# Causal attention with ALiBi in quads of heads: a slot table, the output turned by another route, and the mask of single diagonal pieces moved to VectorE

## The edit

- The order of the slots among the units comes from a table (`SLOTS`) instead of a formula; six slots of the first quad run ahead of the loop instead of four, and the row transposes have fixed places.
- A slot that holds one diagonal piece (8 of the 19 of a quad) gets no mask matmuls. VectorE adds a causal tile from SBUF and takes the maximum in one `tensor_tensor_reduce`, instead of a `tensor_reduce`. The three slots with several diagonal pieces keep their mask matmuls.
- The turned output is no longer a slot of VectorE. Its two halves each take one bank of the ring, at units 6 and 11 (the table's 12th position being 0 to 11); ScalarE copies them to SBUF, VectorE takes one reciprocal of 128 x 32, and GpSimd multiplies.
- The semaphores of the two banks of a slot or pair become one, raised by the last matmul.
- The 16 DMAs of a quad's load go in four parts, each after the one before has landed; part of the first hand-over is reordered.

The diff, cut to its core:

```diff
-HEAD = 4
-TURN_R, NRED = 18, NMAX + 1
+HEAD = 6
...
+SLOTS = [(1, 1), (0, 1), (1, 1), (0, 1), (1, 1), (0, 2), (1, 1), (0, 2), (0, 1), (1, 1), (1, 1), (0, 0)]
...
-ROWS_U = [after_slot(slot_of_end(end) + 2) for end in (END0, END1)]
+ROWS_U = [2, 9]
+TURN_U = [6, 11]
+NORM_U = 4
+INV_R = 3
...
     def places():
-    for u in range(NU):
+    for u in range(NU + 1):
+        if u in TURN_U:
+            turn_at[TURN_U.index(u)], owner[at] = at, ("exp", n_exp)
+            at, n_exp = at + 1, n_exp + 1
...
     # Turner.scalar: the wait for the store moves behind the first copy
-        act.wait_ge(self.qk_store[par], (n >> 1) * 32 + self.STORE0)
...
+        act.wait_ge(self.qk_store[par], (n >> 1) * 32 + self.STORE0)
         act.activation(self.part[0][par][:, :, :], self.full[par][:, :, :], ACT.Copy).then_inc(self.qk_hi, 1)
...
     # QuadLoads.load
+                if base is not None and (t, g) != (1, 0):
+                    sp.wait_ge(self.loaded[s], base + 16 * (len(TERMS) + 1) * (2 * (1 - t) + g))
+                    sp.sem_inc(self.part_seen, 1)
                 sp.dma_start(tile[r0:r0 + N_ALIBI, :, :].bitcast(F32), ...
...
+                pool.affine_select(out=causal[:, :], in_=causal[:, :], compare_op=ALU.is_ge, fill=MASKED, base=CW - P,
+                                   pattern=[[-1, CW]], channel_multiplier=1).then_inc(causal_set, 1)
...
     # attend_stage, sync
+                for k in range(2):
+                    turner.sync(sp, *turner.last_pair(k))
                 quad_in.load(sp, 1, 1, qT[1], kT[1])
-                for k in range(turner.UP):
+                for k in range(2, turner.UP):
                     turner.sync(sp, *turner.last_pair(k))
...
     # gpsimd, at unit NORM_U of the next quad
+                def normalise(at, before):
+                    pool.wait_ge(inv_done, before + 1)
+                    pool.sem_inc(unit_seen, 1)
+                    dst = attn[:, bass.ds(at, 1), :, :].rearrange("p a b (h d) -> p (a b) h d", h=QH)
+                    o = oq[:, :, :].rearrange("p c (b h x) -> p (c b) h x", b=4, h=QH)
+                    pool.tensor_tensor(dst, o[:, :, :, 0:HD], inv[:, :, :].unsqueeze(3).broadcast_to([P, 2 * 4, QH, HD]),
+                                       ALU.mult).then_inc(normed, 1)
...
     # scalar
+                        act.activation(oq[:, c, :], ring[TURN_AT[c] % RING], ACT.Copy).then_inc(exp_done, 1)
...
     # tensor, maxima_slot
-                                           kT[s][rows, p, kc * CW:kc * CW + w], start=not several, stop=not diag or several and x == n - 1)
-                            if x == n - 1 and (several or not diag):
-                                mm.then_inc(red_out[g], 1)
-                    if diag and not several:
-                        for j in range(2):
-                            for g in range(2):
-                                mm = mask(j, g, banks[g][:, w - P:w], P, False, j == 1)
-                                if j == 1:
-                                    mm.then_inc(red_out[g], 1)
+                                           kT[s][rows, p, kc * CW:kc * CW + w], start=not several, stop=x == n - 1)
+                    mm.then_inc(red_out, 1)
...
     # vector, maxima
+                    v.wait_ge(red_out, slot + 1)
+                    one_diag = n == 1 and kc == qb // 4
+                    if one_diag:
+                        v.sem_inc(slot_seen, 1)
                     for g in range(2):
-                        v.wait_ge(red_out[g], slot + 1)
                         src = banks[g][:, 0:n * w]
+                        if one_diag:
+                            v.tensor_tensor_reduce(src, src, causal[:, CW - w:CW], 1.0, MASKED, ALU.add, ALU.max,
+                                                   top[:, g, p, e:e + 1]).then_inc(red_done, 1)
+                            continue
...
-                def normalise(n, slot, banks):
-                    for c in range(2):
-                        v.wait_ge(red_out[c], slot + 1)
-                        o = banks[c].rearrange("p (b h x) -> p b h x", b=4, h=QH)
-                        v.reciprocal(inv[:, 4 * c:4 * c + 4, :], o[:, :, :, HD]).then_inc(inv_done, 1)
-                        v.wait_ge(inv_done, 2 * n + c + 1)
-                        dst = attn[:, bass.ds(n, 1), 4 * c:4 * c + 4, :].rearrange("p a b (h d) -> p (a b) h d", h=QH)
-                        v.tensor_tensor(dst, o[:, :, :, 0:HD], inv[:, 4 * c:4 * c + 4, :].unsqueeze(3).broadcast_to([P, 4, QH, HD]),
-                                        ALU.mult).then_inc(red_done, 1)
+                def invert(upto):
+                    v.wait_ge(exp_done, upto)
+                    o = oq[:, :, :].rearrange("p c (b h x) -> p (c b) h x", b=4, h=QH)
+                    v.reciprocal(inv[:, :, :], o[:, :, :, HD]).then_inc(inv_done, 1)
```

More of the change, by code:

```diff
@@ L94, in piece_cols, with rows_quad @@
     return min(CW, P * (qb + 1) - CW * kc)
-HEAD = 4
-TURN_R, NRED = 18, NMAX + 1
+HEAD = 6
 FIRST, LAST = QUADS, 0
 def slot_at(r):
-    i = HEAD + r - (r > TURN_R)
-    return 1 + i // NMAX, i % NMAX
+    return 1 + (HEAD + r) // NMAX, (HEAD + r) % NMAX
 def slot_of_end(end):
-    return next(r for r in range(NRED) if r != TURN_R and slot_at(r)[1] == end)
+    return next(r for r in range(NMAX) if slot_at(r)[1] == end)
 def has_slot(left, r):
-    return r == TURN_R or slot_at(r)[0] <= left or left == LAST and r in WO_SLOTS
+    return slot_at(r)[0] <= left or left == LAST and r in WO_SLOTS
 def has_unit(left, u):
     return left < FIRST if u < NU1 else left >= 1
+SLOTS = [(1, 1), (0, 1), (1, 1), (0, 1), (1, 1), (0, 2), (1, 1), (0, 2), (0, 1), (1, 1), (1, 1), (0, 0)]
 def spread():
-    out, done, cols = [], 0, [unit_cols(u)[1] for u in range(NU)]
-    for u in range(NU):
[L126 to L130, removed]
+    out, done = [], 0
+    for unit in SLOTS:
+        for n in unit:
+            out.append(range(done, done + n))
+            done += n
+    assert done == NMAX
     return out
 SPREAD = spread()
-assert SPREAD[-1].stop == NRED
-def after_slot(r):
-    return min(NU - 1, next((u for u in range(1, NU) if SPREAD[2 * u - 1].stop > r), NU - 1))
-ROWS_U = [after_slot(slot_of_end(end) + 2) for end in (END0, END1)]
-ROWS_Q = [slot_at(slot_of_end(end))[0] for end in (END0, END1)]
+def rows_quad(c, end):
+    r = slot_of_end(end)
+    return slot_at(r)[0] - all(r not in SPREAD[k] for k in range(2 * ROWS_U[c]))
+ROWS_U = [2, 9]
+ROWS_Q = [rows_quad(c, end) for c, end in enumerate((END0, END1))]
+assert ROWS_Q == [1, 1]
 assert ROWS_U[0] != ROWS_U[1]
-HEAD_ROWS = int(HEAD > END0)
+HEAD_ROWS = 0
 U_TAKE1 = NU1 - 1 + LAG
 U_TAKE0 = LAG - 1
+TURN_U = [6, 11]
+NORM_U = 4
+INV_R = 3
 WO_SLOTS = (0, 1)
@@ L159, in places @@
 def places():
-    exp_at, rows_at, red_at, owner, n_exp = {}, {}, {}, {}, 0
+    exp_at, rows_at, turn_at, red_at, owner, n_exp = {}, {}, {}, {}, {}, 0
     at = 0
-    for u in range(NU):
+    for u in range(NU + 1):
+        if u in TURN_U:
+            turn_at[TURN_U.index(u)], owner[at] = at, ("exp", n_exp)
+            at, n_exp = at + 1, n_exp + 1
+        if u == NU:
+            break
         for c in range(2):
@@ L179, in places @@
                     at += 1
-    return exp_at, rows_at, red_at, owner, n_exp
-EXP_AT, ROWS_AT, RED_AT, OWNER, FULL_E = places()
+    return exp_at, rows_at, turn_at, red_at, owner, n_exp
+EXP_AT, ROWS_AT, TURN_AT, RED_AT, OWNER, FULL_E = places()
 PLACES = -(-len(OWNER) // RING) * RING
-FULL_X = FULL_E - 2
+FULL_X = FULL_E - 4
 def has_rows(left, c):
@@ L197, in has_place @@
         return has_slot(left, number // 2)
+    if at in TURN_AT.values():
+        return True
     if at in ROWS_AT.values():
@@ L221, in red_base @@
     if left == LAST:
-        return HEAD + (QUADS - 1) * NRED + count(1, "red") // 2
-    return (n + 1) * NRED + HEAD
+        return HEAD + (QUADS - 1) * NMAX + count(1, "red") // 2
+    return (n + 1) * NMAX + HEAD
 def unit_base(n, left):
@@ L234, in pairs_before @@
     return sum(unit_pairs(x) for x in range(u) if has_unit(left, x))
-assert count(BUFS, "exp") == FULL_E == count(2, "exp") and count(2, "red") == 2 * NRED
+assert count(BUFS, "exp") == FULL_E == count(2, "exp") and count(2, "red") == 2 * NMAX
 assert all(has_place(FIRST, at) for at in range(PLACES - 2 * RING, PLACES) if at in OWNER)
@@ L252, in build @@
         bank = [psum[:, i, :] for i in range(8)]
-        v_all = sb("v_all", [P, QUADS, SB, QH * HD], F32)
+        v_all = sb("v_all", [P, QUADS + 1, SB, QH * HD], F32)
         z_all = sb("z_all", [P, TILES, D], F32)
@@ L260, in build @@
         mask_k = [sb(f"mask_k{i}", [P, 2, 2 * P], BF16) for i in range(2)]
+        causal = sb("causal", [P, CW], F32)
         qT0 = sb("qT0", [P, 2, S], F32R)
@@ L266, in build @@
         quad_in = QuadLoads(sem, scratch, alibi, alibi_r, ones, low)
-        project_stage(nc, sem, bank, turner, quad_in, v_all, z_all, ident, mask_q, mask_k, qT0, kT0, ones,
```

(118 more changed lines are left out.)

7 lines of the change are left out of this document (3 added, 4 removed).

## The computation

```python
xn = layernorm(x)
qkv = clip(einsum('bsd,ed->bse', xn, w_qkv), -8, 8)
q, k, v = split(qkv, 3, axis=-1)
q = layer_norm(q, q_ln_w, q_ln_b)            # over all 512 features
k = layer_norm(k, k_ln_w, k_ln_b)
q, k, v = (t.reshape(B, S, 32, 16) for t in (q, k, v))
scores = einsum('bqhd,bkhd->bhqk', q, k) * 16 ** -0.5
rel = pos[None, :] - pos[:, None]
scores = where(rel <= 0, scores + slopes[:, None, None] * rel, -inf)
attn = einsum('bhqk,bkhd->bqhd', softmax(scores), v).reshape(B, S, 512)
s = einsum('bsd,ed->bse', attn, w_out)
g = silu(xn @ W.T + bias + lora(xn))
out = x + s * g
```

## Where the time went without the edit

| what | value |
|---|---|
| time, median of 3 runs | 803.78 us (802.12 to 804.06) |
| the profiled execution: time, span | 803.93 us, 802.2 us |
| mean granted TensorE clock over the span | 0.965 |
| busy share: PE, VectorE (DVE), ScalarE (ACT), GpSimd (POOL) | 93%, 71%, 54%, 19% |
| row maxima, L1179, on DVE | x608, 360.2 us busy, 653 ns each |
| mask matmuls, L1025 | x704, 79.1 us busy, 273 ns each |
| GpSimd subtract of two 128x512 tiles, L334 | x32, 1290 ns each |
| q1 DMA queue, share of 16 engines | 43.4% |

### Profiler output for the unedited kernel

One profiled execution on the slowest core, in us unless ns is written; L12 is line 12 of the kernel. 1 busy time (PEld: TensorE's weight loads), 2 busy tenths in 40 slices (PEclk: granted clock), 3 DMA queues, 4 the chain that ended last, 5 costly groups with the idle time before them and its releaser, 6 DMA issues. The chain is left out here.

```text
span 802.2 us, 16730 instructions
## 1 busy us (share of the span) xinstructions
PE 745.1 (93%) x5263; PEld 452.6 (56%) x5263; DVE 571.1 (71%) x1085; ACT 435.1 (54%) x906; POOL 153.7 (19%) x247
## 2 busy tenths in 40 slices
PE   3899999999982899999999999999999999988998
PEld 3688888888860444444444444444444444432786
DVE  1566566656652898898898898888889889851465
ACT  3213343343332276777677677677667767677342
POOL 4001121221222012212212211211211211211220
PEclk8799999999995699999999999999999999999899
DMA  9402332322867075257347347427526635010344
GB/s 292 180 27 82 116 107 91 131 92 79 148 160 154 17 92 94 41 70 96 47 58 100 50 50 100 64 37 99 69 42 88 80 47 76 3 54 1 105 157 157
DMA packets 44738, 71.24 MB, mean 89 GB/s; under 512 B 10372, under 2 KB 27988, under 8 KB 44652
## 3 DMA queue, kind: packets, MB, share of 16 engines
q1 hardware_dynamic: 44636, 67.60, 43.4%
q0 software_dynamic: 64, 3.15, 0.9%
HBM read 47.46 MB, written 24.12 MB: 89 GB/s over the span
## 5 line engine op out<-in xcount | busy, mean ns | idle before, releaser
L1179 DVE TENSOR_REDUCE top<-psum 128x1 f32<-128x512 f32 (+3 forms) x608 | 360.2, 653 | 60.4 <-PE psum L1025 43.2
L970 ACT ACTIVATE prob<-psum 128x512 f32<-128x512 f32 (+1 forms) x512 | 258.0, 577 | 117.8 <-PE psum L1060 117.1
L1039 PE MATMUL psum<-kT,qT 60*128 60x512 f32 (+3 forms) x768 | 176.7, 414 | 22.4 <-ACT full L327 16.1
L1077 PE MATMUL psum<-prob,vq 128*32 128x512 f32 (+3 forms) x1536 | 163.6, 498 | 3.7 <-POOL prob L920 1.3
L1060 PE MATMUL psum<-qT,kT 63*128 63x512 f32 (+3 forms) x768 | 162.3, 415 | 2.8 <-ACT prob L970 0.8
L920 POOL TENSOR_SCALAR_AFFINE_SELECT prob<-prob 128x512 f32<-128x512 f32 x128 | 81.6, 637 | 391.2 <-ACT prob L970 212.8
L1060 PEld LDWEIGHTS psum<-qT,kT 63*128 63x128 f32 x768 | 77.3, 185 | 126.4 <-ACT prob L970 73.4
L1039 PEld LDWEIGHTS psum<-kT,qT 60*128 60x128 f32 x768 | 92.2, 192 | 75.3 <-DVE top L1179 32.0
L334 POOL TENSOR_TENSOR part<-full,part 128x512 fp32r<-128x512 f32 x32 | 41.3, 1290 | 203.3 <-ACT part L330 203.3
L1025 PE MATMUL psum<-mask_k,mask_q 64*128 64x128 bf16 (+1 forms) x704 | 79.1, 273 | 1.2 <-PEq L488 1.2
L647 PE MATMUL psum<-wt_hi,xT_hi 128*128 128x512 f32 x256 | 73.1, 407 | 1.2 <-DVE wt_lo L730 1.2
(11 more groups left out here) (92 smaller groups left out, 578.8 us busy)
## 6 DMA issues: line engine op xcount, KB each, us to landing
kT<-k_scratch SPq DMA_DIRECT2D x96, 128.0 KB
qT<-q_scratch SPq DMA_DIRECT2D x96, 128.0 KB
q_scratch<-part SPq DMA_DIRECT2D x32, 256.0 KB, 2.2
k_scratch<-part SPq DMA_DIRECT2D x32, 256.0 KB, 2.2
xt<-_attn_hidden_states_dram SPq DMA_DIRECT2D x16, 256.0 KB, 2.8
xc<-_attn_hidden_states_dram SPq DMA_DIRECT2D x16, 256.0 KB, 2.8
out_dram<-y SPq DMA_DIRECT2D x16, 256.0 KB, 2.0
kT<-alibi_scratch SPq DMA_DIRECT2D x32, 96.0 KB
```

Of the source, the lines that this page charges most:

```text
L970: act.activation(prob[u % NPROB][:, 2 * j + g, 0:w], src[:, 0:w], ACT.Exp).then_inc(exp_done, 1)
L1039: mm = pe.matmul(banks[g][:, x * w:(x + 1) * w], qT[s][rows, p, qb * P:(qb + 1) * P], kT[s][rows, p, kc * CW:kc * CW + w], start=not sever ...
L1077: mm = pe.matmul(out_t[32 * h:32 * h + 32, q0 - CW * c:q0 - CW * c + w], vq[s][:, kb, h, :], prob[u % NPROB][:, h, 0:w], start=(u == first ...
L1179: v.tensor_reduce(dst, src, AX.X, ALU.max).then_inc(red_done, 1)
```

## Timing with the edit

The edit cost 3.4% of the run time.

The changed kernel takes 831.47 us (827.03 to 834.5, 4 runs) against 803.79 us: a ratio of 1.0345, 95% interval 1.0295 to 1.0394. It is slower.

What follows compares the result with a forecast made beforehand. It took TensorE's order of work as the first bound, VectorE as a near second. The sum was 803.8 - 15 (masks) + 2 (longer end) - 1 (loads), about 790 us, range 770 to 812.

Steps and rivals of the forecast that it cites:

- the term for the loads: Quad loads in parts and reordered first loads: together they move about 1 us, subtracted in the forecast sum.
- my main gain: TensorE's lost mask matmuls: 1.6 us per quad, of which 1.0 reaches the end, about 15 us over 15 quads.
- TensorE's busy time and its lack of shown idle time: Mid-attention: TensorE never seen idle, 98.83 of 100 us busy, so its order of work was taken as first bound.
- My price: VectorE's sixteen add-and-maximum passes: an estimated 0.06 us more each than the plain maximum's 680 ns, 1.0 us per quad.
- The way to the slower side that I named: Add-and-maximum taking twice the plain maximum's time: VectorE gains 9.6 us per quad, about 880 us; slower overall had 0.24.
- The longer chain behind the last quad: At the end of the last quad: a longer chain that gives back about 2 us.
- my 28.6: Time of one quad in us before the change: 14 output copies in 200 us, two per quad, so 7 quads.

## Looking back

### Why the prediction was wrong

**The direction.** I forecast 790 us (770 to 812) and faster; it was 831.47 us and slower. The step that failed is the term for the loads: I wrote that the loads in parts, with the reordered first loads, "move about 1 us". The loads in parts cost 69.9 us: with all 16 DMAs of a load issued at once and everything else as changed, the kernel took 761.56 us. This is the main cause of the outcome: each part of a quad's load waits for the one before it, so the load lands 23 us after its first issue, while TensorE asks for it after about 19 us. TensorE's waits on it are 45.9 us in 13 quads, 3.5 us each. Without that error the forecast would have missed on the other side: 761.56 us lies below the range. The masks, my main gain, were worth nothing, and the rest of the change was worth 40.8 us (both below).

**What the rows could have told.** In the kernel before, a quad's load was first issued at 511.88 us, its DMA traffic lasted to about 528 us, and TensorE reached slot 0 of that quad, the first to need it, at about 534.7 us: 16 us of load in a window of 23 (rows: start us, us, engine; SPq is the queue that issues the DMAs).

```profile
511.88 0.32 SPq L375 DMA_DIRECT2D kT<-alibi_scratch  x1
...
534.72 0.41 PE L1039 MATMUL psum<-kT,qT 60*128 60x128 f32 x1
```

With the new table and the loads at once the same two moments are 19.4 us apart:

```profile
510.00 0.32 SPq L398 DMA_DIRECT2D kT<-alibi_scratch  x1
...
529.42 0.60 PE L1088 MATMUL psum<-mask_k,mask_q 64*128 64x512 bf16 x3
```

In the changed kernel they are 19.4 us apart as well (519.00 to 538.40 us), and there the load takes 23. Of the 3.4 us that the window lost, 2.5 are the shorter quad itself (26.80 us against 29.26); 1.0 is slot 0 coming earlier within it, in the second half of unit 7 instead of the first half of unit 8. A faster loop brings its own deadline forward. The share of the DMA engines in the window of mid-attention (0.46) says nothing about such a deadline.

**What a wait costs beyond itself.** A quad takes 31.95 us in the changed kernel (255.62 us for 8 quads from 324.49 to 580.11 us) and 26.80 with the loads at once. Of the 5.15 us, 3.5 are the wait; the rest, 1.6 us, fits the lower clock behind it (0.54 to 0.61 for 4 us behind one of the waits). Thirteen times 5.15 us is 67 us, and the loop is 67.4 us longer than with the loads at once, so these waits and what follows them account for it. The accounts by stage, in us of the profiled executions (first and last exponential as limits of the loop):

| stage | before | changed | changed, loads at once |
|---|---|---|---|
| up to the first exponential | 272.1 | 261.0 | 262.6 |
| loop, first to last exponential | 464.9 | 498.4 | 431.0 |
| behind the last exponential | 65.2 | 65.1 | 66.0 |
| span | 802.2 | 824.5 | 759.6 |

**The masks.** I gave 1.0 us per quad, 15 us in all, to the mask matmuls that TensorE loses. With the loads at once, a quad takes 26.80 us without them and 26.79 with them back: taking them off TensorE's list and giving VectorE the addition was worth nothing in the loop. The kernel with them back took 783.27 us, 21.7 us more, but in its profiled execution (777.12 us) the two quads in which TensorE pauses for some 6 us, ended by no semaphore, account for the whole difference of 15.7 us between the spans. The longer executions of that kernel have no trace, so the rest of the 21.7 us stays open. TensorE's busy time and its lack of shown idle time were not a proof that any matmul off its list would shorten the loop.

**The add-and-maximum.** My price was right: 724 ns and a read of the accumulator of 141 ns against 680 ns for the plain maximum at 512 columns; two in a row took 1.41 us (536.91 to 538.32 us), two plain ones 1.29 us, so 0.06 us more each, as estimated. VectorE is busy 24.7 us per quad with it and 23.9 with the masks back on TensorE: 0.8 us more, where I had counted 1.0. The way to the slower side that I named, twice the plain maximum's time, did not come. In the trace the one dearer operation is two instructions. That is what the Trainium skill's page "VectorE: DVE Perf Modes" says (Two Vector instructions with no wait between them): an operation that also writes out its accumulator is the main instruction and a read of the accumulator. The trace agrees, with the 141 ns row.

**The head and the end.** The new hand-over and the six slots ahead brought the first exponential 11 us forward, where I had counted hardly anything; TensorE's wait of 16.07 us for ScalarE's first copies in the kernel before is 1.89 us in the changed one. The longer chain behind the last quad, for which I gave 2 us, cost nothing to 0.8 us.

**What remains of the gain.** Without the parts the change is worth 802.33 - 761.56 = 40.8 us (802.33 us is the kernel before, run again beside the variants): about 10 us at the head, and a quad of 26.80 us instead of 29.26 (my 28.6 was counted from 14 copies in 200 us, where starts of successive quads give it better). The 2.46 us per quad come from the table of slots, the output's new route or the joined semaphores; which of them was not tried, and what bounds a quad at 26.80 us is not shown.

### What to carry to other kernels

Before a prefetch is cut into pieces that wait for each other, put two times beside each other: from the first issue to the moment when the consumer reaches it, and the landing time with the pieces one behind the other (here about 16 us at once, 20 us with one wait, 23 us with three). A change that makes the loop faster or moves the work that needs the load shortens the first of them at the same time, here from 23 to 19.4 us. The Trainium skill's page "DMA: Bandwidth & Descriptors" (Rules for kernel authors) advises to issue a DMA early and wait on its semaphore late, since the fixed part of its time then overlaps. This case agrees: issued at once 19.4 us ahead, the load cost TensorE no wait in the loop; in four parts the same 19.4 us were too few. A wait in a queue also holds back everything behind it: the kernel before, with nothing added but the loads in four parts, took 837.79 us, 35.5 us more, with 13 waits of TensorE, 24.5 us, for the small urgent DMAs that stood behind them.

### What was not expected of the hardware

TensorE paused for about 6 us in three places of two runs with no releaser shown: twice in the kernel with the loads at once and the masks back on TensorE, and once in that with each load in two parts. The queue named instruction moved 20 to 22 packets in the executions without a pause, 29 in that with one and 40 in that with two (0.34 MB with the loads at once, 0.48 and 0.66 MB). In the executions without a pause it is silent in mid-attention (with the loads at once, from 339 to 594 us); in each of the three pauses it moved two packets, and seven more in the 80 us behind. That fits instructions being loaded again; why it came in these executions, and for which engine, no run here shows.

I had not counted with the granted clock at all. Behind the wait that ended at 542.07 us it was 0.54 to 0.61 for 4 us, and 3.5 us of wait per quad came to 5.15 us. It did not fall at once behind every wait: the mask matmuls that end it took 0.60 us behind five of the 13 waits and 0.78 to 1.03 us behind the others. But behind every one of the 13 some 2 us of the next 4 had a clock of 0.50 to 0.58.
